# Rotary attention: steps of four heads and half of the queries in place of two heads and all queries

## The diff under test

A step now takes all four heads of the group and one half of the queries. Its first score unit has the heads on the row groups 0 and 1, its second those on 2 and 3. The four column groups of the accumulator are four heads of one half of the queries, where they were two heads of two halves. The normalization writes one block of four token tiles and four heads, in one instruction where there were two, and the semaphore `ao_rdy` counts one where it counted two.

```diff
@@ -2316,12 +2316,12 @@
                 bank = piece_b
                 if turned:
 
-                    pe.wait_ge(ao_rdy, ONE + 2 * turned)
+                    pe.wait_ge(ao_rdy, ONE + turned)
                 pe.wait_ge(used, index)
                 c = half * HALF
                 if kind == "turn_out" and half == 0:
 
-                    pe.wait_ge(ao_rdy, ONE + 2 * NP * (b + 1))
+                    pe.wait_ge(ao_rdy, ONE + NP * (b + 1))
                 if kind in ("q", "q_sw", "k", "k_sw"):
                     w = {"q": wq, "q_sw": wq_sw, "k": wk, "k_sw": wk_sw}[kind]
                     last = nc.tensor.matmul(bank, w[:, :], xT[:, c:c + HALF], start=True, stop=True)
@@ -2343,7 +2343,7 @@
             def score_unit(step, c):
 
                 b, i = step // BS, step % BS
-                g, pp, kt = i // STEPS, i // NT % (G // 2), i % NT
+                g, half, kt = i // STEPS, i // NT % 2, i % NT
                 par, u = g % 2, 2 * step + c
                 if i % STEPS == 0 and c == 0:
                     pe.wait_ge(staged[par], 16 * DMAS * (b * (NG // 2) + g // 2 + 1))
@@ -2353,24 +2353,23 @@
                 if u >= NU:
                     pe.wait_ge(exp_rdy, ONE + u - NU + 1)
                 for s in range(2):
-                    at = 32 * (2 * pp + s)
-                    last = nc.tensor.matmul(unit_b[u % NU][:, s, :], keys[at:at + 32, par, kt * P:(kt + 1) * P], queries[at:at + 32, par, c * HALF:(c + 1) * HALF], start=True, stop=True)
+                    at = 32 * (2 * c + s)
+                    last = nc.tensor.matmul(unit_b[u % NU][:, s, :], keys[at:at + 32, par, kt * P:(kt + 1) * P], queries[at:at + 32, par, half * HALF:(half + 1) * HALF], start=True, stop=True)
                 last.then_inc(score_ps, 1)
 
             def products(b, i):
 
-                par, pp, kt, pair = i // STEPS % 2, i // NT % (G // 2), i % NT, i // NT
+                par, kt, pair = i // STEPS % 2, i % NT, i // NT
                 pe.wait_ge(exp_rdy, ONE + 2 * (b * BS + i) + 2)
                 if i % STEPS == 0:
                     pe.wait_ge(vg_rdy, ONE + G * (b * NG + i // STEPS + 1))
                 if kt == 0:
 
                     pe.wait_ge(acc_sb, ONE + b * NP + pair)
-                for s in range(2):
-                    for half in range(2):
-                        at = 64 * s + 32 * half
-                        last = nc.tensor.matmul(acc_b[at:at + 32, :], vg[par][:, kt, 2 * pp + s, :], probs[:, kt % 4, half, s, :],
-                                                start=(kt == 0), stop=(kt == NT - 1))
+                for hh in range(G):
+                    at = 32 * hh
+                    last = nc.tensor.matmul(acc_b[at:at + 32, :], vg[par][:, kt, hh, :], probs[:, kt % 4, hh // 2, hh % 2, :],
+                                            start=(kt == 0), stop=(kt == NT - 1))
                 last.then_inc(pv_done, 1)
 
             def turn(b, pair, index):
@@ -2379,7 +2378,7 @@
                 pe.wait_ge(acc_sb, ONE + n + 1)
                 pe.wait_ge(used, index)
 
-                pe.wait_ge(ao_rdy, ONE + 2 * n)
+                pe.wait_ge(ao_rdy, ONE + n)
                 for j in range(4):
                     last = nc.tensor.transpose(piece_b[:, j * P:(j + 1) * P], acc[:, pair % 2, j * P:(j + 1) * P], ident[:, :])
                 last.then_inc(accT_ps, 1)
@@ -2473,14 +2472,13 @@
 
                 n = b * NP + pair
                 dve.wait_ge(accT_ps, n + 1)
-                t5 = piece_b.rearrange("p (j s f c) -> p s f j c", j=4, s=2, f=2)
-                recip = own_recips[:, n * 2 * NT:(n + 1) * 2 * NT].rearrange("p (s f j) -> p s f j", s=2, f=2)
-                nc.vector.reciprocal(recip, t5[:, :, :, :, HD]).then_inc(recip_rdy, 1)
+                g, half = pair // 2, pair % 2
+                sums = piece_b.rearrange("p (j h c) -> p j h c", j=4, h=G)
+                recip = own_recips[:, n * 2 * NT:(n + 1) * 2 * NT].rearrange("p (j h) -> p j h", h=G)
+                nc.vector.reciprocal(recip, sums[:, :, :, HD]).then_inc(recip_rdy, 1)
                 dve.wait_ge(recip_rdy, n + 1)
-                for s in range(2):
-                    at = pair * 2 * HD + s * HD
-                    o = ao[:, :, at:at + HD].rearrange("p (f j) c -> p f j c", f=2)
-                    nc.vector.tensor_tensor(o, t5[:, s, :, :, 0:HD], recip[:, s, :, :].unsqueeze(3).broadcast_to([P, 2, 4, HD]), ALU.mult).then_inc(ao_rdy, 1)
+                o = ao[:, 4 * half:4 * half + 4, g * G * HD:(g + 1) * G * HD].rearrange("p j (h c) -> p j h c", h=G)
+                nc.vector.tensor_tensor(o, sums[:, :, :, 0:HD], recip.unsqueeze(3).broadcast_to([P, 4, G, HD]), ALU.mult).then_inc(ao_rdy, 1)
 
             dve.wait_ge(used, NX)
```

## The program it belongs to

```python
def _L1_attn_ref(x, Wq, bq, Wk, bk, Wv, bv, Wo, bo):
    B, S, d = x.shape            # 4, 1024, 128
    H, Dh = (N_HEADS, HEAD_DIM)  # 16, 8
    q = (x @ Wq + bq).reshape(B, S, H, Dh).transpose(0, 2, 1, 3)
    k = (x @ Wk + bk).reshape(B, S, H, Dh).transpose(0, 2, 1, 3)
    v = (x @ Wv + bv).reshape(B, S, H, Dh).transpose(0, 2, 1, 3)
    q = apply_rope(q, rope)
    k = apply_rope(k, rope)
    scores = jnp.einsum('bhqd,bhkd->bhqk', q, k) / math.sqrt(Dh)
    attn = jax.nn.softmax(scores, axis=-1)
    out = jnp.einsum('bhqk,bhkd->bhqd', attn, v)
    out = out.transpose(0, 2, 1, 3).reshape(B, S, d)
    return out @ Wo + bo
...
x = _layernorm(x + _L0_attn_ref(x, ...))
x = _layernorm(x + _L0_ffn_ref(x, ...))
x = _layernorm(x + _L1_attn_ref(x, ...))
x = _layernorm(x + _L1_ffn_ref(x, ...))
```

## Where the time went without the edit

| what | value |
|---|---|
| time, median of 3 runs | 1888.64 us (1888.54 to 1892.25) |
| span of the profiled execution | 1890.9 us |
| granted TensorE clock, mean of the span | 0.969 |
| busy, whole span | PE 1733.5 us (92%), ACT 1271.8 us (67%), DVE 1139.3 us (60%), POOL 942.0 us (50%) |
| rotary stage, first to last score matmul | starts from 1249.5 to 1777.3 us |
| its exponentials (L2308) | 512, 483.5 us busy, mean 1030 ns |
| its score matmuls (L2357) | 1024, 193.7 us busy, mean 467 ns |
| its products (L2372) | 2048, 250.3 us busy, mean 606 ns |
| 1250 to 1300 us | PE 46.11 us, ACT 40.18 us, clock 0.88 |
| 1500 to 1550 us | PE 46.08 us, ACT 48.17 us, clock 1.00 |
| longest waits of ACT for scores, 1249 to 1480 us | 5.00, 2.98, 2.95, 2.72, 2.23 us |

### Profiler output for the unedited kernel

One profiled execution on the slowest core, in us unless ns is written; L12 is line 12 of the kernel. 1 busy time (PEld: TensorE's weight loads), 2 busy tenths in 40 slices (PEclk: granted clock), 3 DMA queues, 4 the chain that ended last, 5 costly groups with the idle time before them and its releaser, 6 DMA issues. The chain is left out here.

```text
span 1890.9 us, 25427 instructions
## 1 busy us (share of the span) xinstructions
PE 1733.5 (92%) x8942; PEld 831.3 (44%) x8942; DVE 1139.3 (60%) x1868; ACT 1271.8 (67%) x2447; POOL 942.0 (50%) x566
## 2 busy tenths in 40 slices
PE   7888579999999999999999999889999999898975
PEld 3433255545555555555454554224333333332354
DVE  5887897986678876688766667332414123120296
ACT  2122115776777678676877777678898998999823
POOL 3555306788876788767888677840000000000033
PEclk9999699999999999999999999889999999999988
DMA  3000000000000000000000000130212212211001
GB/s 85 1 11 1 1 24 11 22 22 11 21 11 22 11 22 22 12 22 11 22 12 21 11 21 5 41 122 24 94 63 69 88 45 68 76 37 37 1 12 36
DMA packets 27863, 59.04 MB, mean 31 GB/s; under 512 B 3840, under 2 KB 14800, under 8 KB 27728
## 3 DMA queue, kind: packets, MB, share of 16 engines
q1 hardware_dynamic: 27728, 57.32, 9.5%
HBM read 38.44 MB, written 18.87 MB: 30 GB/s over the span
## 5 line engine op out<-in xcount | busy, mean ns | idle before, releaser
L894 POOL TENSOR_TENSOR b_psum<-b_psum,b_probs 128x1024 f32<-128x1024 f32 x192 | 463.8, 2416 | 154.2 <-ACT b_probs L1036 147.6
L2308 ACT ACTIVATE c_probs<-banks 128x1024 f32<-128x1024 f32 x512 | 483.5, 1030 | 47.9 <-PE banks L2357 36.8
L1381 DVE TENSOR_TENSOR b_gated<-banks,b_g 128x480 f32<-128x480 f32 x512 | 313.5, 654 | 199.8 <-PE banks L1141 187.7
L1036 ACT ACTIVATE b_probs<-banks 128x1024 f32<-128x1024 f32 x256 | 254.2, 1018 | 212.0 <-PE banks L1174 211.1
L1141 PE MATMUL banks<-b_w,b_xh 128*128 128x480 f32 x1024 | 351.8, 397 | 32.0 <-issue 14.3
L1389 DVE TENSOR_REDUCE b_tok<-b_gated 128x192 f32<-128x960 f32 x256 | 281.4, 1138 | 0.5
L1007 ACT ACTIVATE b_share<-b_o,b_picked 128x64 f32<-128x64 f32 x1080 | 268.7, 337 | 1.5 <-DVE b_o L1414 1.5
L1174 PE MATMUL banks<-b_qq,b_kk 64*128 64x512 f32 x1024 | 261.7, 623 | 1.1 <-DVE b_gated L1381 0.9
L2372 PE MATMUL banks<-c_probs,c_vg 128*32 128x512 f32 x2048 | 250.3, 606 | 2.9 <-DVEq L2423 2.6
L1206 PE MATMUL banks<-b_probs,b_tok 128*64 128x512 f32 x1024 | 249.2, 607 | 2.2 <-ACT b_probs L1036 2.2
L1141 PEld LDWEIGHTS banks<-b_w,b_xh 128*128 128x128 f32 x1024 | 193.6, 189 | 114.0 <-issue 45.9
(11 more groups left out here) (248 smaller groups left out, 1886.3 us busy)
## 6 DMA issues: line engine op xcount, KB each, us to landing
b_raw_w<-in_L_ffn_W SPq DMA_DIRECT2D x32, 480.0 KB, 3.3
c_heads<-c_split SPq DMA_DIRECT2D x24, 512.0 KB
c_keys<-c_heads SPq DMA_DIRECT2D x16, 512.0 KB, 3.7
c_queries<-c_heads SPq DMA_DIRECT2D x16, 512.0 KB, 4.7
c_heads<-c_split SPq DMA_DIRECT2D x8, 384.0 KB
a_xs<-in_L_attn_x SPq DMA_DIRECT2D x4, 512.0 KB, 8.2
out<-d_yo SPq DMA_DIRECT2D x3, 512.0 KB, 3.2
c_heads<-c_split SPq DMA_DIRECT2D x8, 128.0 KB
```

Source lines behind the costliest of these rows:

```text
L894: nc.gpsimd.tensor_tensor(psum[:, par, :], prev, probs[:, i % 4, :], ALU.add).then_inc(psum_rdy, 1)
L1036: nc.scalar.activation(probs[:, i % 4, :], score_b[i % 2], ACT.Exp).then_inc(exp_rdy, 1)
L1381: nc.vector.tensor_tensor(shape(gated[:, t % 2, j, :]), shape(proj_b[u % WAYS][:, 0:HALF_W]), g.unsqueeze(2).broadcast_to([P, 3, HD2, E]), ...
L2308: nc.scalar.activation(probs[:, step % 4, c, :, :], unit_b[u % NU], ACT.Exp, scale=float(HD) ** -0.5).then_inc(exp_rdy, 1)
```

## Expected

ScalarE's exponentials were taken to pace the rotary attention, with TensorE making them wait 36.8 us; 14 us of these waits should go, so 1888.6 - 14 = 1875 us, range 1867 to 1884 us.

## Timing with the edit

Run time stayed within half a per cent, down by 0.4%.

The changed kernel takes 1882.51 us (1881.52 to 1885.92, 4 runs) against 1889.96 us (1888.54 to 1892.25, 4 runs) of the kernel before, run beside it: ratio 0.996, with a 95% interval of 0.9945 to 0.9976. It is 7.45 us faster, and the interval lies clear of 1. The forecast was 1875 us, a saving of 14 us; 1882.5 us lies inside the range of 1867 to 1884 us.

A forecast was written before the change was run, and what follows sets the result against it.

The forecast's parts named there:

- two steps with a projection piece: Rotary attention: TensorE's time falls from 4.27 to 3.81 us, below ScalarE's 3.89 us, so ScalarE no longer waits.
- the 18 us of small waits: Rotary attention: ScalarE's waits for TensorE outside the long ones; about three quarters, 14 us, should go.
- two steps without a piece: Rotary attention: already bound by ScalarE's four exponentials, 3.89 us, so they gain nothing.
- TensorE saves some 50 us of work: Rotary attention: TensorE's work over the whole stage falls by some 50 us, though steps without a piece gain nothing.
- the long waits: Stage handover and pieces where TensorE waits: five ScalarE waits, 15.9 us, plus 3 us for a later one, stay.
- The way to the other side: Rotary attention: more gaps lower TensorE's granted clock; two more such stretches end at 1908 us; chance of slower 0.04.

The follow-up runs named there:

- second pair of profiles: The changed kernel and the kernel before, both profiled again with nothing edited: 1887.76 us against 1895.78 us, ratio 0.9957.

## Review

### Why the prediction was right in its direction and counted too much

**The main cause.** The kernel is faster, 1882.5 us in place of 1890.0, because the two score units that TensorE meets in a row stand on four row groups in place of two. Behind each block of products their four matmuls hold it for 0.44 us in place of 0.66 us. With everything else of the change kept and only the row groups of every second step swapped, so that neighbours share row groups, the first to the last exponential took 532.1 us in place of 516.4, and the kernel 1896.6 us. With VectorE's normalization put back to two instructions it stayed at 516.2 us and 1882.9 us. In the trace of before, the second two of such four start 0.34 us behind the first two; after, all four start within 10 ns. The Trainium skill, "TensorE: Matmul & The Clock Gate", section "The mechanism", says that a weight load overlaps with a matmul in flight only where the row groups differ. The trace agrees in part: on the same row groups the second two matmuls start late, but their weight loads start 0.11 us behind the first matmuls, whose records are 0.50 us long. What holds the matmuls back for the other 0.23 us, no run here shows. The Trainium skill, "TensorE: Matmul & The Clock Gate", section "Measured speedup vs the span model", gives 3.07 times for four row groups of 32 rows; no run here has the four matmuls one by one.

**Step: two steps with a projection piece (work for another batch that TensorE does between score units) fall from 4.27 us of TensorE to 3.81 us, below the 3.89 us of ScalarE, which then no longer waits.** Right in its result. After the change the blocks of products follow each other every 3.90 us, piece or none. Distances of 1.25 to 1.70 us between two exponentials fell from 39 to 8, and ScalarE's listed waits from 36.8 us in 48 places to 21.3 us in 16. But the 3.81 us counted 0.43 us for both fours of score matmuls, and only the four behind the products reached it. The other took 0.52 us (1409.94 - 1409.42), as its second two wait for ScalarE.

**Step: of the 18 us of small waits three quarters, 14 us, come off the end.** This term was mis-sized. The small waits on the list did fall by what was forecast, from 17.9 to 4.5 us, 13.4 us. The stage got only some 9 us of that. A listed wait is the whole idle time of ScalarE at that point, and every cycle keeps a gap there: after the products the next exponential starts 1.17 us behind the last one even when all goes well, 0.12 to 0.14 us more than its work. So each wait that left the list left such a gap behind. Idle time not listed grew from 47.9 - 36.8 = 11.1 us to 36.9 - 21.3 = 15.6 us, by 4.5 us. With 2.1 us off the longer waits the stage got 13.4 + 2.1 - 4.5 = 11.0 us shorter, 527.4 to 516.4 us (525.7 to 516.4, 9.4 us, in a second pair of profiles).

**Step: two steps without a piece are bound by ScalarE.** Their length was right, 3.90 us before and after, their cause was not. Four exponentials in a row need 3 x 0.90 + 0.92 = 3.62 us. A cycle is held by a loop over both engines: exponential (1.03 us), 0.05 us to the score unit that its freed bank lets in, that unit (0.43), the products of two steps (1.85), the next score unit until its exponential starts (0.54), together 3.9 us. With half of the products in that loop, those of one step behind every step, 32 exponentials took 29.44 us where they took 31.09. That other order was slower as a whole, 1900.5 us, since TensorE then waited 28.9 us for VectorE's copy of the accumulator.

**Step: TensorE saves some 50 us of work.** It did not. Its score matmuls were busy for 15.8 us less, 177.9 us in place of 193.7. The 50 us counted both fours of each cycle, but ahead of the products TensorE only waits longer for ScalarE: the second two of those four start on average 0.60 us behind the first two before and 0.61 us after.

**Step: the long waits, five over 2 us (15.9 us) and 3 us for one like them, stay.** Nearly right. The five are now 5.01, 2.98, 2.73, 2.72 and 2.04 us, together 15.5 us; the 3 us were a pair of 1.60 and 1.42 us in a later batch, which became 0.99 and 0.35 us. In the second profile of the kernel before there is one wait of 0.92 us at that place, so this fall need not come from the change, and 9.4 us is the safer figure for the stage.

**From 11 us in the stage to 7.45 us in the time.** This loss was in no term of the sum. In the first pair of profiles the spans differ by 1884.1 - 1890.9 = -6.8 us: the stage -11.0, what is behind it -1.2, and its start +5.35 us, 1255.74 against 1250.39 us. In the second pair they differ by 1885.5 - 1892.4 = -6.9 us: the stage -9.4, its start +1.0, what is behind it +1.4. No instruction ahead of the stage is changed, and in the second profile the kernel before starts it at 1254.8 us as well, so the late start does not need the change. Whether the timed runs held as many of either start is not known. By the medians three comparisons of this row order gave 7.45, 8.0 and 7.8 us (the last with the normalization in two instructions). Each is less than the 9.4 to 11.0 us of the stage, and why stays open.

**The way to the other side,** that more gaps lower TensorE's granted clock in two more stretches of 50 us, did not come. From 1300 to 1770 us the clock is 0.98 to 1.00 in both kernels, and the mean of the span is 0.971 against 0.969 before. In the stretch from 1250 to 1300 us it was 0.83 against 0.88 in the first pair of profiles and 0.83 against 0.85 in the second; those of 0.83 and 0.85 have the late start in this stretch.

### What to carry to other kernels

Look at what stands next to each other in TensorE's order, not only at what one group of matmuls does: here the matmuls of two neighbouring score units ran side by side only where they lay on other row groups, and a boundary where they already do shows the price of both cases in the trace of the kernel before. Count such a saving only where nothing else parts the two units. To price waits that go away, take the length of the cycle with and without them, not the idle time listed, since a part of that idle time belongs to the shortest cycle too. And before calling an engine the bound, compare the distance of its instructions at their closest (0.90 us here) with their mean (0.97 us): a gap that comes back at the same place in each cycle is a loop over two engines.

### What the runs showed of the hardware

VectorE's rotation chain ahead of the stage (the three instructions of lines 2151 to 2153) is held up by GpSimd's long operations, by an amount that hangs on their phase. VectorE and GpSimd in the first profile after:

```profile
1213.62 2.91 POOL L905 TENSOR_TENSOR b_z<-b_z,b_share 128x1280 f32<-128x1280 f32 x1
1213.86 3.22 DVE L2151 TENSOR_TENSOR c_rot<-c_rot,c_part 128x512 f32<-128x512 f32 x1
...
1216.47 2.81 POOL L894 TENSOR_TENSOR b_psum<-b_probs 128x1024 f32<-128x1024 f32 x1
1217.11 2.46 DVE L2152 CAST c_split<-c_rot 128x512 fp32r<-128x512 f32 x1
1219.24 3.06 POOL L905 TENSOR_TENSOR b_z<-b_z,b_share 128x1280 f32<-128x1280 f32 x1
1219.60 3.25 DVE L2153 TENSOR_TENSOR c_split<-c_rot,c_split 128x512 fp32r<-128x512 f32 x1
...
1226.70 0.69 DVE L2151 TENSOR_TENSOR c_rot<-c_rot,c_part 128x512 f32<-128x512 f32 x1
1227.42 0.43 DVE L2152 CAST c_split<-c_rot 128x512 fp32r<-128x512 f32 x1
1227.88 0.69 DVE L2153 TENSOR_TENSOR c_split<-c_rot,c_split 128x512 fp32r<-128x512 f32 x1
```

The same three instructions take 0.69, 0.43 and 0.69 us when GpSimd is idle, and 3.22, 2.46 and 3.25 us when each starts just behind a GpSimd operation and lasts until shortly after its end. In the first profile before, the second chain took this form:

```profile
1213.59 1.75 DVE L2151 TENSOR_TENSOR c_rot<-c_rot,c_part 128x512 f32<-128x512 f32 x1
1215.37 0.43 DVE L2152 CAST c_split<-c_rot 128x512 fp32r<-128x512 f32 x1
1215.84 0.69 DVE L2153 TENSOR_TENSOR c_split<-c_rot,c_split 128x512 fp32r<-128x512 f32 x1
```

It took 1215.84 + 0.69 - 1213.59 = 2.9 us here and 1219.60 + 3.25 - 1213.86 = 9.0 us there. All four profiles with the late start have an instruction of 3.25 us in this chain, and the three with the early start have 1.75, 0.43 and 0.69 us. The Trainium skill, "SBUF — State Buffer", section "SBUF: two separate sides", says that VectorE (in a mode that takes two ports, or with two SBUF inputs while GpSimd reads SBUF) and GpSimd lock a pair of ports for a whole instruction, and whoever comes second waits. The trace agrees in kind: 0.69 us becomes 3.25 us beside a GpSimd operation of 3.06 us. That this chain makes the stage start late is read from the traces and not tried by an edit.
